# Epsilon and slot numbers computed by VectorE with one running sum, and the first mixture's padding rows written by three queues

**Profile.** How to read it: one execution, slowest core, us unless ns; L and a number is a source line. 1 busy time by engine, 2 the same in 40 slices (tenths; PEclk the granted TensorE clock), 3 DMA queues, 4 the chain that set the end, 5 groups by cost and what they waited for, 6 DMA issues and landing times.

```text
span 1307.5 us, 25868 instructions
## 1 busy us (share of the span) xinstructions
PE 1075.1 (82%) x6792; PEld 929.6 (71%) x6793; DVE 585.6 (45%) x2117; ACT 471.3 (36%) x1251; POOL 532.1 (41%) x884
## 2 busy tenths in 40 slices
PE   3999776888524999999995899999885699999995
PEld 2887665676313777777774788888774599999995
DVE  2256544565431566566662466766665111111111
ACT  2576453644001222222220766656642122222221
POOL 2025646556653555555551134444425122222221
PEclk9699887988556999999997999999875799999998
DMA  6133332432264555455554334433311666666666
GB/s 230 49 126 126 103 112 96 130 127 99 81 214 136 152 155 156 155 158 149 160 154 169 115 127 135 138 134 133 94 42 42 176 182 181 181 181 181 181 181 189
DMA packets 98220, 184.13 MB, mean 141 GB/s; under 512 B 15696, under 2 KB 61648, under 8 KB 95696
## 3 DMA queue, kind: packets, MB, share of 16 engines
q1 hardware_dynamic: 75504, 131.30, 33.4%
q0 software_dynamic: 19776, 48.98, 11.7%
q10 hardware_dynamic: 2880, 3.17, 0.7%
HBM read 124.66 MB, written 60.83 MB: 142 GB/s over the span
## 4 chain that ended last, share of the span: by engine, by line
issue 40%; PE 22%; POOL 20%; POOLq 7%; DVE 4%; DVEq 3%; DMA 1%; ACT 1%; SPq 1%; ACTq 0%
PE ps L967 10%; POOL lists L432 8%; PE ps L961 4%; POOL acc L509 4%; PE ps L1176 4%; DVEq L659 3%; POOLq L419 2%; POOL slots L499 2%; POOL rstd L420 2%; POOLq L438 2%; DVE negmax L776 2%; POOLq L441 2%; PE ps L975 2%; PE ps L991 1%; POOL x_res L457 1%
## 5 line engine op out<-in xcount | busy, mean ns | idle before, releaser
L432 POOL DMA_INDIRECT lists<-hrows,gpos x160 | 159.4, 996 | 64.8 <-issue 64.8
L967 PE MATMUL ps<-arena 128*128 (+1 forms) x588 | 143.6, 388 | 13.1 <-DMA arena<-in_wsd 13.1
L499 POOL DMA_INDIRECT slots<-probsT,ids x144 | 140.0, 972 | 33.4 <-issue 32.1
L991 PEld LDWEIGHTS ps<-vv,probsT 128*128 128x128 f32 x1024 | 144.5, 210 | 12.1 <-issue 7.9
L967 PEld LDWEIGHTS ps<-asT,arena 128*128 128x128 f32 x1184 | 146.0, 195 | 7.5 <-issue 2.0
L967 PE MATMUL ps<-asT,arena 128*128 128x128 f32 x1184 | 146.8, 278 | 2.9 <-DMA arena<-in_w 2.9
L991 PE MATMUL ps<-vv,probsT 128*128 128x17 f32 x1024 | 136.3, 267 | 0.0
L1202 PE MATMUL ps<-arena,probsT 128*128 x576 | 136.2, 379 | 0.0
L967 PEld LDWEIGHTS ps<-arena 128*128 128x128 f32 x588 | 107.4, 193 | 25.4 <-issue 12.8
L1009 PE MATMUL ps<-con,probs 128*128 128x128 f32 x512 | 90.2, 304 | 39.9 <-ACT probs L529 39.3
L1202 PEld LDWEIGHTS ps<-arena,probsT 128*128 128x128 f32 x576 | 103.9, 190 | 11.1
(11 more groups left out here) (209 smaller groups left out, 1863.6 us busy)
## 6 DMA issues: line engine op xcount, KB each, us to landing
arena<-in_w SPq DMA_DIRECT2D x152, 256.0 KB, 2.9
arena<-lists SPq DMA_DIRECT2D x152, 160.0 KB, 2.5
arena<-slots SPq DMA_DIRECT2D x16, 1024.0 KB, 6.1
arena<-in_we SPq DMA_DIRECT2D x16, 768.0 KB, 5.5
arena<-in_w SPq DMA_DIRECT2D x16, 512.0 KB, 4.1
arena<-lists SPq DMA_DIRECT2D x39, 134.0 KB, 2.1
ctxk<-in_ctx SPq DMA_DIRECT2D x32, 128.0 KB, 2.2
ctxv<-in_ctx SPq DMA_DIRECT2D x32, 128.0 KB, 2.4
```

The lines of the kernel that those rows point to most:

```text
L432: pool.indirect_dma_start(out=lists[l], out_offset=bass.IndirectOffsetOnAxis(ap=gpos[odd][:, k:k + 1], axis=0), in_=rows[:, 0:ROWS[l]], in ...
L499: pool.indirect_dma_start(out=slots, out_offset=bass.IndirectOffsetOnAxis(ap=ids0[:, 2 * j + k:2 * j + k + 1], axis=0), in_=yo0[j][:, k * ...
L967: mm = pe.matmul(dst, lhs(c), rhs(c), start=c == 0, stop=c == KC - 1)
L991: mm = pe.matmul(AV[:, hd * VW:(hd + 1) * VW], probsT[:, g % 2, n, :], vv[:, hd, :], start=True, stop=True)
```

**Starting point.**

| what | us |
|---|---|
| median of 3 runs | 1311.72 (1308.32 to 1312.35) |
| the profiled execution | 1309.35, its span 1307.5 |
| TensorE (PE) busy | 1075.1 (82%) |
| POOL busy | 532.1 (41%) |
| DVE busy | 585.6 (45%) |
| scatters of the first mixture, POOL L432, 160 of both mixtures | 159.4 busy, 996 ns each |
| chain that ended last | issue 40%, PE 22%, POOL 20% |

**Task.**

```python
x = x + L0_xattn(layernorm(x), ctx)          # 16 heads of 16
x = x + L0_ffn(layernorm(x))                 # 32 experts, 8 per token, and a shared expert
x = x + L1_xattn(layernorm(x), ctx, mask)
x = x + L1_ffn(layernorm(x))                 # 8 experts, 2 per token

def _layernorm(x, axis=-1, eps=1e-05):
    m = jnp.mean(x, axis=axis, keepdims=True)
    v = jnp.var(x, axis=axis, keepdims=True)
    return (x - m) / jnp.sqrt(v + eps)

# L0_ffn, the choice of experts: sigmoid scores plus a bias, the best 4 of 8 groups, then 8 experts
tki = jax.lax.top_k(masked, TOPK)[1]
tkw = jnp.take_along_axis(scores, tki, axis=1)
tkw = tkw / (tkw.sum(-1, keepdims=True) + 1e-20) * SCALE
routed = jnp.einsum('tei,ehi->th', g * u * combine[:, :, None], w_down)
```

**Modification.** VectorE adds epsilon after each variance and writes `vare`, so POOL's power needs neither its addition nor its drain. VectorE also writes the slots with one scan over 32 experts, behind the weights; POOL's `slots_of` and its wait go. POOL writes 8 of the 32 paddings of the first mixture, after its last scatter; SyncE and ScalarE write 12 each. The second mixture's padding stays as it was.

```diff
-        def tails(eng, kind, l, half):
+        SHARE = {0: (0, 3, 6, 8), 1: (0, E1 // 8, E1 // 4, E1 // 4)}
+        def tails(eng, kind, l, part):
             eng.wait_ge(sem(f"tails{l}"), 1)
-            with eng.Fori(half * EN[l] // 8, (half + 1) * EN[l] // 8) as e:
+            with eng.Fori(SHARE[l][part], SHARE[l][part + 1]) as e:
                 for r in load_values(kind, tail[l], e * 4, 4, EN[l] * CAP):
-                    eng.dma_start(lists[l][bass.ds(r, P), :], pads[l][:]).then_inc(sem(f"tail_out{l}"), 16)
+                    eng.dma_start(lists[l][bass.ds(r, P), :], pads[l][:]).then_inc(sem(f"tail_out{l}" if part < 2 else "tail_pool0"), 16)
...
             def experts(l):
                 tails(sp, mybir.EngineType.SP, l, 0)
-                sp.wait_ge(sem(f"tail_out{l}"), 16 * EN[l])
+                sp.wait_ge(sem(f"tail_out{l}"), 16 * 4 * SHARE[l][2])
+                if l == 0:
+                    sp.wait_ge(sem("tail_pool0"), 16 * 4 * (SHARE[0][3] - SHARE[0][2]))
...
             def power(l, k, t):
                 pool.wait_ge(sem(f"var{l}_{k}"), t + 1)
-                pool.tensor_tensor(vare[:, k:k + 1], stat2[:, k, 1:2], epsc[:], ALU.add)
-                pool.drain()
                 pool.tensor_tensor(rstd[:, k:k + 1], vare[:, k:k + 1], con[:, C_HALF:C_HALF + 1], ALU.pow).then_inc(sem(f"rstd{l}_{k}"), 1)
...
-            def slots_of(t, rows):
-                pool.tensor_copy(above[0][:, 0:E0], picks[0][:, bass.ds(t * E0, E0)])
-                pool.drain()
-                for n in range(5):
-                    pool.tensor_tensor(above[1 - n % 2][:, 0:E0], above[n % 2][:, 0:E0], above[n % 2][:, 1 << n:E0 + (1 << n)], ALU.add)
-                    pool.drain()
-                slot = rows[:, D:].rearrange("p (e n) -> p e n", n=2)[:, :, 1]
-                pool.tensor_tensor(slot, above[1][:, 0:E0], con[:, bass.ds(t + C_SLOT, 1)].to_broadcast([P, E0]), ALU.add)
...
                         if on[-4]:
-                            pool.wait_ge(sem("picks0"), i - 3)
-                            pool.tensor_tensor(scrap[:, 3:4], zeros[:, 0:1], zeros[:, 0:1], ALU.add)
-                            slots_of(i - 4, rows)
                             scatter(0, i - 4, rows, quad % 2, 0, 2)
...
             def experts0():
+                tails(pool, mybir.EngineType.Pool, 0, 2)
                 pool.wait_ge(sem("tables0"), 1)
...
             def variance(l, k, src):
                 link(dve.bn_stats(stat[:, k, 0:6], src))
-                dve.bn_aggr(stat2[:, k, :], stat[:, k, 0:6]).then_inc(sem(f"var{l}_{k}"), 1)
+                link(dve.bn_aggr(stat2[:, k, :], stat[:, k, 0:6]))
+                dve.tensor_scalar(vare[:, k:k + 1], stat2[:, k, 1:2], EPS, None, ALU.add).then_inc(sem(f"var{l}_{k}"), 1)
...
-                link(dve.tensor_scalar(row[:, :, 0], comb[:], wsum[:, 1:2], ROUTE_SCALE, ALU.mult, ALU.mult))
+                dve.tensor_scalar(row[:, :, 0], comb[:], wsum[:, 1:2], ROUTE_SCALE, ALU.mult, ALU.mult)
+                link(dve.tensor_tensor_scan(row[:, :, 1], ones[:, 0:E0], picks_t, con[:, bass.ds(t + C_SLOT, 1)], ALU.mult, ALU.add))
```

More of the change, by code:

```diff
@@ L174, in build @@
         vare = sb("vare", [P, 3])
-        epsc = sb("epsc", [P, 1])
         rstd = sb("rstd", [P, 3])
@@ L197, in build @@
         new1, nxt1, now1 = sb("new1", [P, 2]), sb("nxt1", [P, 2]), sb("now1", [P, 2])
-        above = [sb(f"above{j}", [P, 2 * E0]) for j in range(2)]
         ids1 = sb("ids1", [P, 1], U32)
@@ L402, in _ @@
             pool.memset(vv[:, :, DK:VW], 1.0).then_inc(sem("consts"), 1)
-            pool.memset(epsc[:], EPS)
             pool.memset(gsc[:], -BIG).then_inc(sem("consts"), 1)
@@ L408, in _ @@
                 pool.memset(pads[m][:], 0.0)
-                pool.memset(above[m][:], 0.0)
             pool.wait_ge(sem("con_in"), 16)
```

**Estimate beforehand.** The prediction took POOL to bound the first attention stage. Its terms, -24 late steps, -16 middle steps, +10 padding and -2 second attention stage, summed to -32 us, so 1279 us, with a range of 1260 to 1300.

**After the run.** The edit saved 4.4% of the run time.

The changed kernel takes 1253.44 us (median of 4 runs, 1248.23 to 1257.0) against 1311.12 us: a ratio of 0.956, 95% interval 0.9517 to 0.9602. That is 57.7 us less, where 32 were predicted. The profiled execution took 1248.23 us, its span is 1246.6.

A forecast was written before the change was run, and what follows sets the result against it.

The forecast's parts named there:

- POOL bounds the first attention stage: First attention stage: POOL sets the pace; a late step lasts 17.32 us, with no POOL wait but its own drains.
- the middle steps: Eight steps of the first attention stage: 2 us won in each, 16 us, at most 4 a step because of TensorE.
- the landing of scatters: Middle steps: VectorE also waits for scatters to land, once for 6.17 us, which the change doesn't shorten.
- The late steps: Last six steps of the first attention stage: slots and epsilon with its drain leave POOL, 4 us each, 24 us.
- the drain of the indices: Late steps, on POOL: the drain that stays takes back part of the freed waiting behind scatters, say 1.5 us.
- The padding on POOL: End of the first attention stage: eight paddings behind POOL's last scatter, at the scatters' pace, add 10 us.
- The second attention stage: Second attention stage: gains a few us at most, counted as 2, since TensorE is at nine tenths already.
- The way to a slower kernel: First attention stage: scatter landings pace it, the remaining drain takes all freed, paddings add: 1320 us; chance of slower 0.03.

**Why the prediction was too small.**

**POOL bounds the first attention stage: right.** In this stage VectorE's layer norms waited 66.2 us for POOL's powers in the profile before and 1.5 us after. With the slots moved alone the kernel was 35 us faster (ratio 0.973), with epsilon moved alone 42 us (ratio 0.967). From the experts' start on, which includes the second attention stage, no gain shows.

**The main cause of the gain: POOL worked out slots and drained between scatters ahead of each power, and VectorE's layer norm waited for that power.** In the eight loop steps of the kernel before, a drain ahead of a power left POOL idle for 1.0 to 5.4 us, 40.6 us in 16 of them, and VectorE stood 42.0 us waiting for powers. Moving epsilon alone, and with it the drain, took 33.6 us from the loop; moving the slots alone took 23.2; both together took 35.8. The two overlap, so neither is the cause by itself: whichever goes first gains most. Epsilon with its drain is the larger part either way: 33.6 against 23.2 us when moved first, 12.5 against 2.1 when moved second. An addition of 0.2 us with a drain, put back ahead of each power of the changed kernel, lengthened it by 26.8 us (1280.25 against 1253.44). In the profiles it is 31.4 us, 10.6 of them in the loop.

**The step that failed: the middle steps, counted at 2 us each and 16 in all, with a ceiling of 4 us because a step of 21 us holds 16.95 us of TensorE.** They gave 35.8 us, 4.5 a step, and an ordinary one went to 15.9 us, below that "floor". The 16.95 us were no floor, for two reasons. The window they were read in was wider than the step: cut at the bias rows, the step lasts 20.4 us and holds 16.18 us of TensorE in 112 operations, not 16.95 in 117. And a busy time taken from an engine that stands waiting need not stay: an ordinary step of the changed kernel holds 14.6 us in as many operations, at a granted clock of 1.00 (the level of 2.4 GHz) where it was 0.92 (between 1.2 and 2.4). One long step of the changed kernel shows the same within one trace: VectorE waited 6.32 us for scatters to land, TensorE stood still for 6.61, the clock of that step was 0.86, and its TensorE work took 16.85 us in 115 operations. Over the eight loop steps TensorE's busy time fell from 132.6 to 120.0 us and the clock rose from 0.90 to 0.98 (the stretch shows 894 of TensorE's operations after and 931 before, so part of the fall is fewer operations). That the clock accounts for the rest is argued from these rows and not shown: two steps of the kernel before held 14.97 and 14.53 us at 0.90 and 0.87. "TensorE: Matmul & The Clock Gate" of the Trainium skill, Part 1, says that the gate sets the clock by how busy the engine has been lately. The loop agrees, with 1.00 in the steps of 16 us and 0.86 in the one of 24. Between 32 and 60 us the busy time beside the clock doesn't tell it: in the kernel before TensorE was busy 26.8 of 28 us at 0.61, and with epsilon moved alone 26.5 of 28 at 1.00.

The second half of that step also failed. I let the landing of scatters, one wait of 6.17 us, stand for a limit on the middle steps. A wait of VectorE of that size came once in the eight loop steps, before and after. What recurred were its waits for POOL's powers, 42.0 us in 8 waits.

**The late steps: near in total, not in their terms.** They were counted at 4 us in each of the last six steps, 24 us, and the way from the fourteenth bias row to the last scatter gave 22.9. But that way has eight steps. The last six, from the sixteenth bias row on, gave 17.7 us (99.5 to 81.9), and the two ahead of them 5.3, which no term had. The count took epsilon out of all six, though only three of them have a power. Alone, epsilon gave 6.9 us in the late steps and the slots 12.9. Part of the slots' time came back at the drain of the indices, as expected: in the loop it rose from 0.79 to about 1.5 us, and in the last three steps to 2.55, 2.39 and 4.64. So the nearness of 24 to 22.9 is partly luck.

**The padding on POOL: right in kind, mis-sized.** I took 10 us, eight times the pace of the indirect scatters. POOL issued the plain transfers at 0.54 us each, 4.33 for the eight, and the way from the last scatter to the experts grew by 4.9 us. "Perfetto Trace Analysis" of the Trainium skill, in the section "DMA Instruction — SWDGE (GPSIMD)", says that such a row ends with the writing of the descriptors and not with the data; the trace agrees, as POOL's row ends at 340.7 us and SyncE's first load starts only at 344.0. With the padding of the changed kernel put back on the queues of SyncE and ScalarE alone that way took 6.9 us, but the kernel's time (ratio 0.958, 0.952 to 0.964) can't be told from the changed one's (0.956, 0.952 to 0.960).

**The second attention stage: predicted at 2 us, nothing found.** It loses the same additions and drains, and from the experts' start to the end the profile went from 898.7 to 899.5 us. That doesn't exclude 2 us: two kernels with the same code from there on took 899.5 and 891.3. VectorE's waits for powers were 17.1 us in that stage before, so a wait taken away there shortened nothing that shows.

**What I hadn't counted: the start, 7.9 us in the two profiles.** It is not all the change's. The three kernels with a drain ahead of the power took 90.9 to 91.8 us to the sixth bias row, all with a clock of 0.61 between 32 and 60 us. The three without it took 83.0 (the changed kernel), 88.0 (epsilon alone) and 89.1 (the changed kernel with its padding on two queues). The first and the last of these have the same code in that stretch and differ by 6.1 us, with clocks of 0.93 and 0.69. So 2 to 3 us seem the drain's and the rest the execution's own, which is an estimate from one profile of each; this wasn't settled. By terms: 35.8 + 22.9 + 7.9 - 4.9 - 0.8 = 60.9 us in the profiles, and 57.7 in the medians.

The way to a slower kernel (landings pace the stage and the remaining drain takes back what is freed, 1320 us) did not come: the index drain took back 0.7 us in a loop step.

**What stays open.** What holds the ordinary loop step of the changed kernel at 16 us was not isolated; TensorE is busy 14.6 us of it, and POOL waits for VectorE. How much of the step's gain is the clock's was not isolated either. Nor was it tried what lets scatters land late, about once in eight steps, at 6.3 us a time.

**What to carry to other kernels.**

Here a drain on the engine that issues indirect DMAs cost 1.0 to 5.4 us behind an operation of 0.2 us, so its price can't be read from the operation ahead of it. Where another engine waits for the second of two dependent operations, try the first on another engine. Before a busy time is taken as a floor, cut its window at the step's own events and read the granted clock beside it: 16.2 us at 0.92 became 14.6 at 1.00 once waits were removed. And when two removals shorten the same step, measure each alone, since their gains needn't add.

**What the runs showed of the hardware that I had not expected.**

- A drain of POOL behind scatters never idled under 1.4 us in the steady loop of the changed kernel. At its longest in the kernel before it ended at 169.23 us, and VectorE's wait for an earlier tile's scatters ended at 169.44: as if the drain waited for transfers too. Only the times show this.
- POOL issued eight plain transfers of 160 KB in 4.33 us, 0.54 each. An indirect scatter of the same size took it 0.96 us and a gap of 0.30.
- VectorE's scan over 32 columns takes 0.27 us. POOL's slots, its seven operations and the drains among them, took 4.03 us.
